# New orders of the steps in a four-layer kernel: x loaded first, the prologue laid out anew, the loop and the last part in other orders

### What is the reference?

```
h = LN(x); delta = softplus(h @ Wd.T + bd); dA = exp(-softplus(A_log) * delta)
z = (dA - 1) / (A + eps) * (h @ WB.T + bB) / (cumprod(dA, shifted) + eps)
x += LN((Ct * Ct * cumsum(z)) @ Wo.T + bo)                     # l0: state space layer, Ct the shifted product
h = LN(x); x += LN(h @ W.T + b + (h @ V_r) @ C.T)              # f0: linear with a low rank correction
q = LN(x); x += LN(softmax(q wq.T wk q.T / 4) @ v, transposed, reshaped, @ wo.T)   # a
h = LN(x); h = bitlinear(h, w_fc) + gate * (h @ v.T @ fast_b.T @ u.T)
x += LN(bitlinear(max(h, 0) ** 2, w_proj))                     # f1; bitlinear: weights to -1, 0, 1 times mean |w|
```

### What does the change do?

Only the lists of steps change; no instruction is added or taken away. x is issued first of all transfers and w_proj last, behind the third transpose of l0. The prologue's lists of all engines stand in new orders. In the loop, each engine's list is permuted, and the next x is loaded behind the first store where it was loaded before the a_T transposes. The lists of the last part are permuted too. The diff, cut to the lists that are spoken of here:

```diff
 PE_FIRST = steps("""
-    rank_T.0 o_T.0 lin.0 qk.0 ssm_T.0 l0_proj.0 big_T.0 l0_proj.1 big_all.0 u_T.0 u_fast.0 wo_T.0 l0_out.0 l0_out.1
-    l0_out.2 l0_out.3 u_bound.0 pr_T.0 f0_out.0 f0_out.1 f0_out.2 f0_out.3 pr_scales.0 fc_T.0 fc_T.1 pr_T.1 G.0 G.1
+    rank_T.0 qk.0 ssm_T.0 lin.0 o_T.0 l0_proj.0 wo_T.0 big_T.0 l0_proj.1 big_all.0 u_T.0 u_fast.0 u_bound.0 l0_out.0
+    l0_out.1 pr_T.0 l0_out.2 l0_out.3 pr_T.1 f0_out.0 f0_out.1 f0_out.2 f0_out.3 fc_T.0 fc_T.1 pr_scales.0 G.0 G.1
     V.0 V.1
 """)
 PE_STEPS = steps("""
-    scores.0 scores.1 scores.2 scores.3 scores.4 pv.0 l0_proj.0 scores.5 l0_proj.1 pv.1 pv.2 scores.6 wo.0 scores.7
-    pv.3 pv.4 wo.1 l0_out.0 pv.5 l0_out.1 l0_out.2 wo.2 pv.6 l0_out.3 pv.7 fc.0 wo.3 f0_out.0 fc.1 fc.2 f0_out.1
-    fc.3 f0_out.2 fc.4 fc.5 fc.6 f0_out.3 fc.7 proj.0 proj.1 proj.2 proj.3 G.0 G.1 V.0 V.1
+    scores.0 scores.1 scores.2 scores.3 scores.4 pv.0 l0_proj.0 l0_proj.1 scores.5 pv.1 scores.6 wo.0 pv.2 scores.7
+    pv.3 pv.4 wo.1 l0_out.0 l0_out.1 pv.5 l0_out.2 wo.2 l0_out.3 pv.6 pv.7 f0_out.0 wo.3 fc.0 fc.1 fc.2 f0_out.1
+    fc.3 fc.4 fc.5 f0_out.2 fc.6 f0_out.3 fc.7 proj.0 proj.1 proj.2 proj.3 G.0 G.1 V.0 V.1
 """)
 ACT_FIRST = steps("""
-    rank_T.0 l0_hi.0 fc_sums.0 o_T.0 l0_hi.1 l0_hi.2 lin.0 l0_hi.3 ssm_T.0 w_hi.0 qk.0 A_exp.0 pr_sums.0 l0_proj.0
-    l0_proj.1 abs.0 exp.0 ln.0 A_ln.0 ct.0 dA.0 w_hi.1 u_T.0 wo_T.0 u_fast.0 w_hi.2 w_hi.3 l0_ysq.0 l0_ysq.1 w_hi.4
-    f0_xsq.0 f0_xsq.1 l0_ysq.2 f0_hi.0 l0_ysq.3 f0_hi.1 f0_xsq.2 f0_xsq.3 f0_hi.2 f0_hi.3 f0_ysq.0 f0_ysq.1 pr_T.0
-    a_xsq.0 a_xsq.1 f0_ysq.2 a_hi.0 f0_ysq.3 a_xsq.2 a_hi.1 a_xsq.3 a_hi.2 a_hi.3 fc_T.0 pr_scales.0 fc_T.1 pr_T.1
-    G.0 G.1 V.0 V.1
+    A_exp.0 rank_T.0 l0_hi.0 l0_hi.1 qk.0 l0_hi.2 ssm_T.0 fc_sums.0 l0_hi.3 w_hi.0 lin.0 o_T.0 l0_proj.0 l0_proj.1
+    abs.0 exp.0 ln.0 A_ln.0 pr_sums.0 ct.0 w_hi.1 u_T.0 wo_T.0 dA.0 w_hi.2 w_hi.3 u_fast.0 l0_ysq.0 l0_ysq.1
+    f0_xsq.0 f0_hi.0 f0_xsq.1 l0_ysq.2 l0_ysq.3 f0_hi.1 f0_xsq.2 pr_T.0 f0_hi.2 f0_xsq.3 f0_ysq.0 f0_hi.3 f0_ysq.1
+    a_xsq.0 w_hi.4 f0_ysq.2 a_xsq.1 a_hi.0 f0_ysq.3 a_xsq.2 a_hi.1 a_xsq.3 a_hi.2 a_hi.3 fc_T.0 pr_T.1 pr_scales.0
+    fc_T.1 G.0 G.1 V.0 V.1
 """)
...
 DVE_FIRST = steps("""
-    l0_stat.0 l0_cen.0 l0_stat.1 l0_stat.2 l0_stat.3 l0_lo.0 l0_cen.1 l0_cen.2 l0_cen.3 ssm_norm.0 fc_scale.0
-    l0_lo.1 l0_lo.2 l0_lo.3 w_lo.0 biggest.0 u_gate.0 big_max.0 scales.0 rows.0 delta.0 A_coef.0 cum.0 v_max.0
-    l0_proj.0 l0_proj.1 pr_scale.0 rden.0 num.0 z.0 s.0 w.0 xs.0 pr_sign.0 l0_res.0 l0_res.1 w_lo.1 f0_lo.0 l0_res.2
-    f0_lo.1 l0_res.3 u_bound.0 f0_lo.2 h_scale.0 f0_lo.3 f0_res.0 f0_res.1 fc_sign.0 f0_res.2 f0_res.3 a_lo.0 a_lo.1
-    a_lo.2 a_lo.3 w_lo.2 fc_lo.0 w_lo.3 G.0 G.1 w_lo.4 V.0 fc_lo.1 V.1
+    l0_stat.0 l0_stat.1 l0_cen.0 l0_cen.1 l0_stat.2 l0_cen.2 ssm_norm.0 l0_stat.3 l0_cen.3 l0_lo.0 l0_lo.1 v_max.0
+    l0_lo.2 fc_scale.0 l0_lo.3 w_lo.0 biggest.0 l0_proj.0 big_max.0 scales.0 rows.0 delta.0 A_coef.0 cum.0 l0_proj.1
+    u_gate.0 pr_scale.0 rden.0 num.0 z.0 s.0 w.0 xs.0 pr_sign.0 w_lo.1 l0_res.0 l0_res.1 u_bound.0 f0_lo.0 l0_res.2
+    f0_lo.1 l0_res.3 f0_lo.2 fc_sign.0 f0_lo.3 f0_res.0 f0_res.1 w_lo.2 f0_res.2 a_lo.0 h_scale.0 f0_res.3 a_lo.1
+    a_lo.2 a_lo.3 fc_lo.0 w_lo.3 fc_lo.1 G.0 G.1 V.0 w_lo.4 V.1
 """)
 DVE_STEPS = steps("""
...
-    sq_lo.4 sq_lo.5 f0_res.3 proj.0 sq_lo.6 sq_lo.7 a_lo.1 a_lo.2 proj.1 a_lo.3 f1_ystat.0 f1_ystat.1 proj.2
-    f1_ystat.2 proj.3 G.0 f1_ystat.3 G.1 V.0 V.1
+    f0_res.2 f0_res.3 sq_lo.6 sq_lo.7 proj.0 a_lo.1 proj.1 a_lo.2 a_lo.3 f1_ystat.0 proj.2 f1_ystat.1 f1_ystat.2
+    proj.3 f1_ystat.3 G.0 G.1 V.0 V.1
 """)
...
 POOL_STEPS = steps("""
-    l0_cen.0 l0_stat.0 l0_cen.1 l0_stat.1 l0_cen.2 l0_stat.2 l0_cen.3 l0_stat.3 den.0 a_ysq.0 f1_xsq.0 a_ysq.1
-    l0_ysq.0 f1_xsq.1 f0_xsq.0 l0_ysq.1 a_ysq.2 l0_ysq.2 f0_xsq.1 l0_ysq.3 f1_xsq.2 f0_xsq.2 f0_xsq.3 a_ysq.3
-    f1_xsq.3 f0_ysq.0 sq.1 a_xsq.0 f0_ysq.1 sq.3 f0_ysq.2 a_xsq.1 sq.5 f0_ysq.3 sq.7 a_xsq.2 a_xsq.3 f1_ystat.0
-    f1_ystat.1 f1_ystat.2 f1_add.0 f1_add.1 f1_ystat.3 keep.0 f1_add.2 f1_add.3
+    l0_stat.0 l0_cen.0 l0_cen.1 l0_cen.2 l0_stat.1 l0_stat.2 l0_stat.3 l0_cen.3 den.0 a_ysq.0 f1_xsq.0 a_ysq.1
+    l0_ysq.0 l0_ysq.1 f1_xsq.1 f0_xsq.0 l0_ysq.2 f0_xsq.1 a_ysq.2 l0_ysq.3 f1_xsq.2 f0_xsq.2 f0_xsq.3 f0_ysq.0
+    a_ysq.3 f1_xsq.3 sq.1 f0_ysq.1 sq.3 a_xsq.0 sq.5 f0_ysq.2 f0_ysq.3 sq.7 a_xsq.1 a_xsq.2 a_xsq.3 f1_ystat.0
+    f1_ystat.1 f1_ystat.2 f1_ystat.3 keep.0 f1_add.0 f1_add.1 f1_add.2 f1_add.3
 """)
...
 SP_FIRST = steps("""
-    w_fc.0 x.0 w_lin.0 w_pr.0 w_vo.0 w_low.0 w_ssm.0 w_qk.0 w_rows.0 l0_T.0 l0_T.1 l0_T.2 l0_T.3 f0_T.0 f0_T.1
+    x.0 w_ssm.0 w_lin.0 w_low.0 w_qk.0 w_rows.0 w_vo.0 w_fc.0 l0_T.0 l0_T.1 l0_T.2 w_pr.0 l0_T.3 f0_T.0 f0_T.1
     f0_T.2 f0_T.3 a_T.0 a_T.1 a_T.2 a_T.3 load.0
 """)
 SP_STEPS = steps("""
-    pT.0 l0_T.0 l0_T.1 pT.1 l0_T.2 l0_T.3 pT.2 pT.3 pT.4 pT.5 pT.6 pT.7 f1_T.0 f1_T.1 f0_T.0 f1_T.2 f0_T.1 f0_T.2
-    f1_T.3 f0_T.3 load.0 a_T.0 a_T.1 a_T.2 a_T.3 store.0 store.1
+    pT.0 l0_T.0 l0_T.1 l0_T.2 l0_T.3 pT.1 pT.2 pT.3 pT.4 pT.5 pT.6 pT.7 f1_T.0 f0_T.0 f1_T.1 f0_T.1 f0_T.2 f1_T.2
+    f1_T.3 f0_T.3 a_T.0 a_T.1 a_T.2 a_T.3 store.0 load.0 store.1
 """)
```

More of the change, by code:

```diff
@@ L53 @@
 """)
 ACT_STEPS = steps("""
[L55 to L59, removed]
@@ L60 @@
-    sq.4 sq_hi.3 sq_hi.4 sq_hi.5 fc.6 f0_ysq.3 fc.7 sq.6 a_xsq.2 sq_hi.6 sq_hi.7 a_hi.1 a_xsq.3 a_hi.2 a_hi.3
+    scores.0 ph.0 l0_hi.0 scores.1 l0_hi.1 scores.2 l0_hi.2 l0_hi.3 ph.1 ph.2 scores.3 pv.0 l0_proj.0 scores.4
+    l0_proj.1 ph.3 abs.0 exp.0 ln.0 pv.1 ph.4 ct.0 scores.5 a_ysq.0 ph.5 pv.2 dA.0 scores.6 f1_xsq.0 pv.3 f1_hi.0
+    ph.6 pv.4 a_ysq.1 l0_ysq.0 scores.7 l0_ysq.1 ph.7 f1_xsq.1 pv.5 f0_xsq.0 l0_ysq.2 f0_xsq.1 a_ysq.2 f0_hi.0
+    f0_hi.1 f1_hi.1 l0_ysq.3 f1_xsq.2 f0_xsq.2 pv.6 pv.7 f0_xsq.3 f0_hi.2 f0_ysq.0 a_ysq.3 f1_hi.2 f0_hi.3 f1_xsq.3
@@ L61 @@
+    fc.0 f1_hi.3 sq.0 fc.1 fc.2 sq_hi.0 a_xsq.0 sq.2 sq_hi.1 fc.3 f0_ysq.1 fc.4 sq_hi.2 sq.4 sq_hi.3 fc.5 sq_hi.4
+    f0_ysq.2 fc.6 f0_ysq.3 sq_hi.5 a_hi.0 fc.7 sq.6 a_xsq.1 sq_hi.6 sq_hi.7 a_xsq.2 a_hi.1 a_xsq.3 a_hi.2 a_hi.3
     f1_norm_y.0 G.0 f1_norm_y.1 G.1 f1_norm_y.2 V.0 V.1 f1_norm_y.3
@@ L69 @@
+    l0_lo.2 fc_scale.0 l0_lo.3 w_lo.0 biggest.0 l0_proj.0 big_max.0 scales.0 rows.0 delta.0 A_coef.0 cum.0 l0_proj.1
+    u_gate.0 pr_scale.0 rden.0 num.0 z.0 s.0 w.0 xs.0 pr_sign.0 w_lo.1 l0_res.0 l0_res.1 u_bound.0 f0_lo.0 l0_res.2
+    f0_lo.1 l0_res.3 f0_lo.2 fc_sign.0 f0_lo.3 f0_res.0 f0_res.1 w_lo.2 f0_res.2 a_lo.0 h_scale.0 f0_res.3 a_lo.1
+    a_lo.2 a_lo.3 fc_lo.0 w_lo.3 fc_lo.1 G.0 G.1 V.0 w_lo.4 V.1
 """)
 DVE_STEPS = steps("""
-    l0_stat.0 scores.0 l0_stat.1 scores.1 l0_stat.2 pl.0 scores.2 l0_stat.3 l0_lo.0 l0_lo.1 pl.1 scores.3 l0_lo.2
@@ L77 @@
-    f1_ystat.2 proj.3 G.0 f1_ystat.3 G.1 V.0 V.1
+    l0_stat.0 l0_stat.1 scores.0 l0_stat.2 scores.1 rinv.0 l0_stat.3 pl.0 scores.2 l0_lo.0 l0_lo.1 scores.3 l0_lo.2
+    l0_lo.3 rinv.1 pl.1 scores.4 pl.2 pv.0 l0_proj.0 rinv.2 pl.3 rinv.3 l0_proj.1 rinv.4 scores.5 delta.0 pv.1 cum.0
+    pl.4 scores.6 rden.0 a_res.0 num.0 pv.2 z.0 pl.5 s.0 pv.3 w.0 xs.0 pv.4 rinv.5 scores.7 pl.6 f1_lo.0 a_res.1
+    l0_res.0 rinv.6 pl.7 pv.5 l0_res.1 f0_lo.0 a_res.2 rinv.7 l0_res.2 f1_lo.1 l0_res.3 pv.6 pv.7 f0_lo.1 a_res.3
@@ L78 @@
+    f1_lo.2 f0_res.0 f0_lo.2 f1_lo.3 sq_lo.0 sq_lo.1 f0_lo.3 f0_res.1 sq_lo.2 sq_lo.3 sq_lo.4 sq_lo.5 a_lo.0
+    f0_res.2 f0_res.3 sq_lo.6 sq_lo.7 proj.0 a_lo.1 proj.1 a_lo.2 a_lo.3 f1_ystat.0 proj.2 f1_ystat.1 f1_ystat.2
+    proj.3 f1_ystat.3 G.0 G.1 V.0 V.1
 """)
 POOL_FIRST = steps("""
-    l0_stat.0 l0_stat.1 l0_stat.2 l0_stat.3 fc_below.0 den.0 keep.0 pr_below.0 l0_ysq.0 l0_ysq.1 f0_xsq.0 f0_xsq.1
+    l0_stat.0 l0_stat.1 l0_stat.2 l0_stat.3 fc_below.0 den.0 pr_below.0 l0_ysq.0 l0_ysq.1 f0_xsq.0 keep.0 f0_xsq.1
@@ L83 @@
 POOL_STEPS = steps("""
-    l0_cen.0 l0_stat.0 l0_cen.1 l0_stat.1 l0_cen.2 l0_stat.2 l0_cen.3 l0_stat.3 den.0 a_ysq.0 f1_xsq.0 a_ysq.1
-    l0_ysq.0 f1_xsq.1 f0_xsq.0 l0_ysq.1 a_ysq.2 l0_ysq.2 f0_xsq.1 l0_ysq.3 f1_xsq.2 f0_xsq.2 f0_xsq.3 a_ysq.3
-    f1_xsq.3 f0_ysq.0 sq.1 a_xsq.0 f0_ysq.1 sq.3 f0_ysq.2 a_xsq.1 sq.5 f0_ysq.3 sq.7 a_xsq.2 a_xsq.3 f1_ystat.0
-    f1_ystat.1 f1_ystat.2 f1_add.0 f1_add.1 f1_ystat.3 keep.0 f1_add.2 f1_add.3
+    l0_stat.0 l0_cen.0 l0_cen.1 l0_cen.2 l0_stat.1 l0_stat.2 l0_stat.3 l0_cen.3 den.0 a_ysq.0 f1_xsq.0 a_ysq.1
+    l0_ysq.0 l0_ysq.1 f1_xsq.1 f0_xsq.0 l0_ysq.2 f0_xsq.1 a_ysq.2 l0_ysq.3 f1_xsq.2 f0_xsq.2 f0_xsq.3 f0_ysq.0
+    a_ysq.3 f1_xsq.3 sq.1 f0_ysq.1 sq.3 a_xsq.0 sq.5 f0_ysq.2 f0_ysq.3 sq.7 a_xsq.1 a_xsq.2 a_xsq.3 f1_ystat.0
+    f1_ystat.1 f1_ystat.2 f1_ystat.3 keep.0 f1_add.0 f1_add.1 f1_add.2 f1_add.3
 """)
 PE_LAST = steps("""
-    scores.0 scores.1 scores.2 scores.3 scores.4 pv.0 scores.5 pv.1 pv.2 scores.6 wo.0 pv.3 scores.7 pv.4 wo.1 pv.5
+    scores.0 scores.1 scores.2 scores.3 scores.4 pv.0 pv.1 scores.5 wo.0 scores.6 pv.2 pv.3 scores.7 pv.4 wo.1 pv.5
     wo.2 pv.6 pv.7 wo.3 fc.0 fc.1 fc.2 fc.3 fc.4 fc.5 fc.6 fc.7 proj.0 proj.1 proj.2 proj.3
```

(16 more changed lines are left out.)

### What did one profiled run look like?

The page is one execution under the profiler, slowest core; times in us unless marked ns, Lnnn a source line. Parts: engine busy times, 40 slices in busy tenths (PEclk is TensorE's granted clock), DMA queues, the critical chain, the costliest instruction groups (busy, mean ns, idle before and its releaser), DMA issues.

```text
span 544.0 us, 8845 instructions
## 1 busy us (share of the span) xinstructions
PE 469.8 (86%) x2969; PEld 303.7 (56%) x2969; DVE 369.3 (68%) x743; ACT 396.8 (73%) x891; POOL 194.1 (36%) x282
## 2 busy tenths in 40 slices
PE   1827989879699999888899999996999999988993
PEld 0513545346576586455765765465855864766472
DVE  5688683977865675968765677879746857474362
ACT  2765792658799965767899946786999756565962
POOL 3523330601153455602334446301634360011346
PEclk9965578999899999999899999999999999999998
DMA  8400432294354071582453142852643213676102
GB/s 336 101 0 1 78 69 87 39 156 78 74 101 90 9 156 40 114 147 54 89 111 66 56 99 78 148 106 55 116 77 58 44 53 77 117 117 98 20 1 77
DMA packets 138623, 46.16 MB, mean 85 GB/s; under 512 B 134653, under 2 KB 134846, under 8 KB 138334
## 3 DMA queue, kind: packets, MB, share of 16 engines
q1 hardware_dynamic: 138590, 45.80, 40.4%
HBM read 8.03 MB, written 4.19 MB: 22 GB/s over the span
## 4 chain that ended last, share of the span: by engine, by line
PE 33%; ACT 24%; issue 19%; DVE 16%; DMA 3%; POOL 3%; SPq 1%; POOLq 0%; DVEq 0%; ACTq 0%
PE ps_S L647 14%; PE ps_T L647 12%; ACT xn_f L878 7%; ACT pr L985 4%; DVE nmax L1277 3%; ACT r L995 3%; PE ps_F L691 3%; ACT xn_b L878 2%; ACT xn_f L890 2%; DMA xb<-in_v_o_weights 2%; DVE st_l L1175 2%; ACT pr L991 2%; DVE r L1297 1%; DVE ph L1273 1%; PE ps_F L647 1%
## 5 line engine op out<-in xcount | busy, mean ns | idle before, releaser
L647 PE MATMUL ps_T<-vv,pT 128*128 128x256 f16 x768 | 88.9, 273 | 5.9 <-DVE xb L1191 5.3
L647 PE MATMUL ps_S<-xT_a,gT 128*128 128x512 f16 x384 | 87.1, 379 | 5.4 <-ACT pr L954 5.3
L647 PE MATMUL ps_S<-xT_b,w_fc 128*128 128x512 f16 x384 | 85.8, 379 | 2.0 <-DMA xT_b<-xn_b 2.0
L647 PEld LDWEIGHTS ps_T<-vv,pT 128*128 128x128 f16 x768 | 74.9, 98 | 20.0 <-issue 7.4
L647 PEld LDWEIGHTS ps_S<-xT_a,gT 128*128 128x128 f16 x384 | 36.1, 98 | 51.2 <-ACT pr L954 10.7
L647 PEld LDWEIGHTS ps_S<-xT_b,w_fc 128*128 128x128 f16 x384 | 36.7, 98 | 46.1 <-issue 3.5
L647 PE MATMUL ps_T<-t_pr,r 128*128 128x256 f16 x512 | 57.1, 273 | 2.3 <-DVE r L1297 2.3
L954 ACT ACTIVATE pr<-ps_S,nmax,c_qk 128x1024 f32<-128x1024 f32 x32 | 38.5, 1202 | 25.5 <-DVE nmax L1280 24.8
L647 PEld LDWEIGHTS ps_T<-t_pr,r 128*128 128x128 f16 x512 | 49.9, 98 | 9.7 <-DVE r L1297 3.2
L1273 DVE TENSOR_TENSOR ph<-pr,ph 128x1024 f16<-128x1024 f32 x32 | 38.7, 1211 | 10.6 <-ACT ph L961 10.6
L1362 POOL TENSOR_TENSOR rs_f<-ms_f,half_neg 128x2 f32<-128x2 f32 x32 | 26.0, 811 | 48.0 <-ACT xn_b L878 29.0
(11 more groups left out here) (225 smaller groups left out, 981.0 us busy)
## 6 DMA issues: line engine op xcount, KB each, us to landing
xin<-in_L_attn_x SPq DMA_DIRECT2D x8, 512.0 KB, 4.5
out<-xb SPq DMA_DIRECT2D x16, 256.0 KB, 2.3
r<-in_w_fc SPq DMA_DIRECT2D x1, 1024.0 KB, 4.8
r<-in_w_proj SPq DMA_DIRECT2D x1, 1024.0 KB, 8.7
xb<-in_v_o_weights SPq DMA_DIRECT2D x1, 512.0 KB, 9.7
xb<-in_q_k_weights SPq DMA_DIRECT2D x1, 512.0 KB, 10.4
xT_f<-xn_f SPq DMA_TRANSPOSE x32, 3.3
pT<-ph SPq DMA_TRANSPOSE x32, 4.3
```

Source lines behind the costliest of these rows:

```text
L647: last = pe.matmul(dst, lhsT, rhs, start=(n == 0), stop=(n == len(terms) - 1))
```

### How long did it take before?

| | |
|---|---|
| time, median of 3 runs | 545.44 us (544.57 to 547.05) |
| the profiled execution: its own time | 546.05 us |
| its span | 544.0 us |
| PE (TensorE matmul) busy | 469.8 us (86%) |
| ACT (ScalarE) busy | 396.8 us (73%) |
| DVE (VectorE) busy | 369.3 us (68%) |
| POOL (GpSimd) busy | 194.1 us (36%) |
| mean granted clock of TensorE | 0.949 |
| chain that ended last: PE, ACT, issue, DVE | 33%, 24%, 19%, 16% |

### What was expected?

The prediction took TensorE to bound each loop pass, and waits on ScalarE and VectorE chains the prologue. Prologue gains of 3, 2 and 1 us plus 1 us from the loop gave 545.4 - 7 = 538.5 us, range 532 to 543.5 us.

### Faster or slower?

The edit saved 1.6% of the run time.

The changed kernel takes 536.65 us (median of 4 runs, 535.44 to 538.02); the kernel before took 545.01 us in the same comparison. The ratio is 0.9844, 95% interval 0.9805 to 0.9883: 8.4 us less.

What follows compares the result with a forecast made beforehand.

Steps and rivals of the forecast that it cites:

- TensorE bounds a pass, and the swaps give 0.3 us per pass: Loop: TensorE is busy 110.87 of 120 us, so swaps touch only 9 us idle; about 0.3 us per pass, 1 us in all.
- the chain from the biggest weights to delta: Prologue: with x and small weights loaded first, the biggest-weights step and the delta chain start about 3 us earlier.
- u_bound: Prologue: 3.71 us of TensorE moved ahead of l0_out; may hold up l0_out.0 by about 1 us, counted as 2 us gain.
- fc_sign: Prologue: 3.16 us of VectorE moved ahead of f0_lo.3, partly filling idle time; 1 us gain.
- The strongest rival: Loop: x late in each pass, VectorE standing about 3.5 us; 10 us loss against 6 us gain, 549.5 us; slower: chance 0.07.

### Why was the prediction right on the time and wrong on where it comes from?

The main cause of the measured outcome (545.0 to 536.65 us) is the new order of the loop's lists, which the prediction had put at 1 us. With the lists of the loop and of the last part alone the kernel took 537.22 us, ratio 0.9838, as much as the whole change (0.9844); the last part gave 0.6 us of it in the profiled execution. With the prologue's lists alone it took 544.00 us, ratio 0.9961, and the G products started only 0.1 us earlier. The forecast of 538.5 us held by luck, because two errors cancelled: almost 6 us too many for the prologue and some 7 us too few for the loop.

**That TensorE bounds a pass, and the swaps give 0.3 us per pass:** this step failed. TensorE is busy for 92% of a pass, but the 9 us left are real waits, and they are what an order can remove. At the full clock a pass went from 116.1 to 114.1 us, and the waits from 9.0 to 7.2 us. It lies in one stretch: a pv product that waited 1.7 us for VectorE to free its bank, and the second product with wo that waited 2.7 us for VectorE's read, together 4.4 us, took 1.25 us of waits after the change. That is 3.2 us less, of which 1.2 us came back further down. By the times, about half of the loop's gain comes from the early scan chain: with only the first part of the loop's lists in the new order (the l0 transposes and l0_proj.1 ahead) the kernel took 541.85 us, 4.1 us less than before. In that kernel the wait of 2.7 us was still there, and behind it the granted clock fell from 2.4 to 1.2 GHz in every pass, at 1.26 us each. Without these falls its pass would take about 114.8 us (an estimate: 116.07 - 1.26), so at the full clock the early scan chain is worth 1.3 of the 2.0 us per pass.

**What the other half of the loop's gain hangs on** is narrowed down, but not shown. These 4.6 us (541.85 to 537.22 us) are in large part the clock: in the profiled executions it fell three times, at 1.26 us, with the early scan chain alone, and once, at about 0.8 us, with all lists of the loop and the last part new, which makes 3 us (an estimate). At the full clock it is 0.7 us per pass. Which step of the lists takes the 2.7 us wait away, and with it this half, is open. It is not the place of scores.7: with scores.7 put back in the changed kernel, the time was 535.37 us and a pass 114.12 us, and with scores.7 moved late on top of the early scan it was 542.84 us. Left are TensorE's own list, with the first product with wo ahead of pv.2, the later part of the loop's lists, and the lists of the last part. They were not run alone.

**That the chain from the biggest weights to delta starts 3 us earlier in the prologue:** this came. The step began 4.6 us earlier (24.32 to 19.70 us), and delta 2.7 us earlier (32.70 to 29.98 us); 1.9 us were lost between them, as TensorE's product for the maximum stood in its list behind l0_proj.1, which waited until 24.31 us for the last l0 transpose.

**That u_bound, TensorE's 3.7 us between l0_out and f0_out, gives 2 us when it is moved ahead of l0_out:** this failed. The hold-up was there, and larger: xs was ready at 44.7 us and l0_out.0 started at 46.5 us, 1.8 us later, where 1 us was forecast. What failed is the gain behind it. The first f0_out needs the transpose of its input, which landed 3.0 us behind its issue, and in both kernels it started 3.1 us behind that issue (58.04 and 61.17 us before, 55.40 and 58.53 us after). Before, TensorE's 3.7 us of u_bound ran beside this chain over ScalarE, VectorE and the transpose; with them gone, TensorE stood 2.4 us in their place. From l0_out.0 to f0_out.0 it took 12.1 us where it had taken 13.5 us, so 1.4 us came of the 3.7 us. Left in its old place behind an l0_out.0 at 44.7 us, u_bound would have given an f0_out.0 at 58.2 us (an estimate: 44.7 + 13.5), no later than the 58.5 us measured. So the 2 us were about nothing, and the 2.6 us by which f0_out.0 came earlier are those of xs, which was ready 2.9 us earlier (47.6 to 44.7 us).

**That fc_sign, 3.2 us of VectorE, gives 1 us when it is moved ahead of f0_lo.3:** this was wrong in sign. There it held f0_lo.3 and the first f0 residual. TensorE waited 2.33 us, and its next product ran at the half clock: the third f0_out took 3.2 us. With fc_sign put back, that product started 1.3 us earlier at the full clock, and G at 81.80 us, one execution of each. In the changed kernel 0.3 us were left at G of the 2.6 us that were ahead at f0_out.0. Ahead of G stood moreover the product for the scales of w_proj (2.1 us at the half clock) and ScalarE's copy of it, which moved there in the change. They can have cost little: the last transpose that G waits for was issued at 79.15 us (79.64 us before), and with the 3.1 us that it took to land before, it was there at about 82.3 us (an estimate). So most was lost ahead of the transposes, and what took the part that fc_sign did not take was not run alone. The G products then took 7.42 us where they had taken 6.94 us, more of them at the half clock, and the V products started at 89.99 us where they had started at 89.84 us: nothing of the prologue's gain was left.

**The strongest rival, that x is late in each pass, did not come.** The load was issued 5.0 us ahead of its first reader, as the prediction had it (5 to 6 us), and no wait for x appears in the loop.

**The clock.** The same loop lists gave passes of 116.1 and 117.3 us in one execution of the kernel before, and in the slower one the granted clock fell to half behind the 2.7 us wait. Of 16 runs of that kernel on one chip, the 8 with a mean granted clock of 0.952 took 544.6 to 545.9 us and the 8 with 0.949 took 546.1 to 548.0 us. The Trainium skill, in "TensorE: Matmul & The Clock Gate", section "What's actually happening", says that the same kernel runs a different number of its first matmuls at the lower clock from run to run, as what the gate watches is not started anew with the kernel. These runs agree in that the clock differs between runs of one kernel. Each fall costs 0.7 to 1.3 us. So a difference of 2 to 3 us between kernels can come by way of the clock, without shorter waits. With VectorE's read of pv.3 alone moved ahead, the wait of 2.7 us was split into 0.7 and 2.0 us, a pass at the full clock was no shorter (116.2 us), and the kernel took 3.0 us less than before. The clock fell in no pass of its profiled execution, and its mean was above that of all 16 runs of before in all of its 7 runs (0.954 to 0.958), so this is more than the chance of one execution. With the prologue's lists alone the kernel took 2.0 us less, and in its profiled execution the clock fell in none of the three passes behind the same wait of 2.7 us. Its 10 runs spread over mean clocks of 0.946 to 0.958, so whether its 2.0 us are the clock's is not shown.

### What carries over to other kernels?

Even where the busiest engine is busy for over 90%, as TensorE was here with 92% of a pass, list its remaining waits by pass and add them up: a new order is worth what it takes from that sum, here 2 of 9 us. A single moved step can shift a wait to the next product: 2.7 us for `on` became 0.7 us and 2.0 us for xs. A step that two engines hand on must be moved in both lists: with the row maximum of scores.7 moved back on VectorE alone, ScalarE stood 3.3 us and TensorE got a new wait of 2.3 us. A gain early in a chain is worth only what is left of it at the stage's last wait: 2.6 us ahead at the first f0_out were 0.3 us at G. Compare passes at the same granted clock before you trust a difference of 1%, and look at how far the start of a stage varies between kernels with the same lists ahead of it, here by 1.9 us.

### What did the hardware show that was not expected?

A wait of 2.7 us can be followed by a stretch at half clock, and need not be: with the early scan this happened in 3 of 3 passes, in the kernel before in 2 of 3, with the prologue's lists alone in 0 of 3. In the changed kernel it also happened in the first and the third pass, behind no wait longer than 0.7 us close by: 0.59 and 0.66 us, with 1.3 us of work between them. There the third product with wo took 2.34 and 2.44 us where it takes 1.47 us at the full clock. The second pass had the same two waits, and no fall. What sets off a fall is not shown.
